# Attention and feed-forward in one kernel: a ring of twelve exponential tiles, a causal triangle of scores, and other borders between stages

## The chip, the cores and the metric

One NeuronCore of a Trainium2 chip runs the whole program. The metric is the device time of one execution in microseconds (us). TensorE is called PE, VectorE DVE, ScalarE ACT, GpSimd POOL and SyncE SP, as in the profile.

## What is computed

Eight sequences of 128 tokens with 512 features go through four layers, each fed by the one before, with the residual sums that the kernel's `xres` holds:

1. a conditional linear layer, whose weight is one of 8, picked for each sequence by an index;
2. causal attention with 32 heads of 16 features, 8 key/value heads and rotary positions (the token budgets of the reference span all 128 tokens, so that only the causal mask is left);
3. a linear layer with a bias and a low-rank adapter that is picked for each sequence (`W`, `lora_As`, `lora_Bs`);
4. a gated feed-forward with 1376 hidden features and 4-bit-like integer weights `(q - 7.5) * scale * 0.005`, each product with a low-rank part.

The core of the attention in the reference, for one sequence:

```python
scores = jnp.einsum('bhqd,bhkd->bhqk', q, k) / math.sqrt(HEAD_DIM)
final = jnp.where(allowed, scores, NEG)      # allowed: k_pos <= q_pos
attn = jax.nn.softmax(final, axis=-1)
out = jnp.einsum('bhqk,bhkd->bhqd', attn, v)
```

## The kernel before

Each engine has a list of instructions written out by hand; semaphores alone set the order between engines. The sequences go in two halves (`i`) of NB = 4 batches (`b`), 512 tokens to a half, with features on the partitions. Products that need more than the PE's fast float format are split into a high and a low part (`..._hi` on ACT by a copy, `..._lo` on POOL or DVE by a subtraction), and `split3` makes three matmuls of 512 columns of one product.

A half runs through these stages: the conditional layer; six projections (`project`: k, four groups of q, v); rotary positions (`rotate` on DVE, `rope_sum` on POOL); the attention; the output projection (`wow`); the second linear layer (`w2`, with `loraA`, `loraBp`); eleven tiles of gate and up; the down projection in six chunks, whose integer weights are made floats half by ACT and half by DVE (`convert`).

The attention keeps the softmax stable in two passes over the scores.

- First pass: `scores` makes queries by keys for four key heads in one bank (a matmul that writes the mask, then one that adds the scores), DVE takes the maximum over the keys (`maxima`), PE turns the maxima (`turn_max`), DVE stores them negated (`store_shift`), and SP copies them by DMA into row 3 and row 67 of `q4` (`load_shift`). The three banks of `S_BANK` are used in turn, and `ORDER` is the list of their uses; the first `FIRST` stand ahead of the loop, and `issue_next` and `read_next` take the next ones.
- Second pass: `scores_turned` makes keys by queries with the shift added, ACT takes the exponential into one of eight `slots`, and POOL zeroes what is above the diagonal with a select. Eight such tiles make a batch. `values(b, c)` and `sums(b, c)` multiply them with v and with ones, c = 0 for the first four tiles and c = 1 for the other four. An exponential waits for the `sums` of the batch before that read its slot.
- The result of a batch is copied out (`evacuate`, ACT), multiplied by the reciprocals of DVE (`normalise`, POOL) and split (`attention_hi`, ACT; `attention_lo`, POOL). For the last batch, DVE multiplies, and ACT and POOL split it in four pieces.

The order of PE in the loop over b is: pair(b,0), two uses of `ORDER`, pair(b,1), two more, values(b-1,1), sums(b-1,1), one use, pair(b,2), two, pair(b,3), two, values(b,0), sums(b,0). `keep_warm` issues matmuls whose result nobody reads.

SP's queue holds in this order: the packing of k and q, `load_shift(0)`, eight loads of the adapters (`load_lora`), in half 0 the weights `gB` and `dB` (line 343), `load_shift(1)` to (3), and `load_w2` (line 326), which waits for the last turned scores. After the loop ACT splits `w2` (line 502) behind the four pieces of the last batch, and POOL's four subtractions (line 638) stand there too.

In the down projection `wait_convert` lets DVE and ACT write weight chunk m once `s_dn` says that the chunk before it in that place was read. `s_dn` rises five times in a half; the wait counts six for a half.

## Time and profile before

| | us |
|---|---|
| runs (three) | 403.96, 404.10, 406.53; median 404.1 |
| the profiled execution, its time | 405.43 |
| the profiled execution, its span (first to last instruction) | 402.6 |
| PE busy | 370.1 (92%) |
| DVE, ACT, POOL busy | 235.7, 157.5, 155.4 |
| mean granted clock of PE | 0.961 of full speed |

The span is what the trace shows; the time holds 2.8 us more around it. A matmul is pipelined, so its listed duration (0.39 us for 512 columns) is longer than the distance to the next one (0.227 us at full clock). Of two matmuls on the upper and the lower 64 rows, and of four on strips of 32 columns, the trace shows that they overlap.

### The profile page before, as it was taken

To read this page: it belongs to the slowest core of one execution; us is meant where nothing else is said; L and a number is where in the kernel's file an instruction comes from. 1 tells how busy PE (TensorE), PEld (TensorE's weight loads), DVE (VectorE), ACT (ScalarE), POOL (GpSimd) and SP (SyncE) were. 2 spreads that over 40 slices of the span, in tenths; PEclk is the share of its full clock that TensorE was granted. 3 is DMA by queue.
4 is the path that set the end of the run, shared out by engine and by line. 5 is a ranking of instruction groups with operands and counts; after the bars stand their busy time and mean duration, and the time that the engine had idled before them with its cause. 6 is when DMAs were issued, how large, how long until landed. Compare 5 with 4: busy or idle time off the path is not lost.

```text
span 402.6 us, 5121 instructions
## 1 busy us (share of the span) xinstructions
PE 370.1 (92%) x1856; PEld 260.0 (65%) x1856; DVE 235.7 (59%) x361; ACT 157.5 (39%) x274; POOL 155.4 (39%) x154
## 2 busy tenths in 40 slices
PE   6999987889989999999999997988899999999893
PEld 2988432223777888887899853422287788888682
DVE  0068685844635579995422777583531548999315
ACT  1256144442633267673002322445331326676200
POOL 6035953566760013324033372457765001424200
PEclk9899989988989999999999998896999999999999
DMA  7953731003213634345084272000502043433002
GB/s 224 409 184 129 264 88 69 3 1 106 87 55 126 241 104 147 115 131 211 0 240 180 78 285 70 15 2 3 209 22 84 0 156 118 145 112 124 0 0 105
DMA packets 21130, 46.72 MB, mean 116 GB/s; under 512 B 2674, under 2 KB 8690, under 8 KB 19826
## 3 DMA queue, kind: packets, MB, share of 16 engines
q1 hardware_dynamic: 18514, 45.28, 32.0%
q10 hardware_dynamic: 2592, 1.13, 1.1%
q8 instruction: 14, 0.23, 0.2%
q14 instruction: 10, 0.08, 0.1%
HBM read 36.31 MB, written 2.10 MB: 95 GB/s over the span
## 4 chain that ended last, share of the span: by engine, by line
PE 72%; DVE 9%; DMA 5%; POOL 5%; issue 3%; ACT 2%; SPq 2%; ACTq 1%; DVEq 0%; POOLq 0%
PE bank L1118 10%; PE bank L1117 10%; PE bank L879 6%; PE bank L880 5%; PE bank L881 5%; PE bank L1147 4%; PE bank L1148 4%; PE bank L1006 4%; PE bank L910 4%; DVE nrm L736 3%; PE bank L996 3%; DMA bias<-in_c_b_dram 3%; PE bank L1122 2%; PE bank L886 2%; PE bank L956 2%
## 5 line engine op out<-in xcount | busy, mean ns | idle before, releaser
L1117 PE MATMUL bank<-arena,wf 128*128 128x512 f32 x176 | 68.5, 389 | 0.0
L1118 PE MATMUL bank<-arena,wf 128*128 128x512 f32 x176 | 68.5, 389 | 0.0
L626 POOL TENSOR_SCALAR_AFFINE_SELECT slots<-slots 128x512 f32<-128x512 f32 x64 | 38.8, 635 | 41.2 <-ACT slots L488 41.1
L488 ACT ACTIVATE slots<-bank 128x512 f32<-128x512 f32 x64 | 33.7, 603 | 47.1 <-PE bank L983 47.0
L716 DVE TENSOR_REDUCE mx<-bank 128x4 f32<-128x512 f32 x64 | 41.0, 682 | 17.2 <-PE bank L960 16.6
L517 ACT ACTIVATE wf<-stage 128x512 fp32r<-128x512 int32 x32 | 20.1, 634 | 57.7 <-PE bank L1122 40.4
L646 POOL TENSOR_TENSOR xc<-slots,xc 128x512 fp32r<-128x512 f32 x8 | 11.0, 1375 | 78.7 <-ACT xc L534 78.7
L736 DVE RECIPROCAL nrm<-bank 128x128 f32<-128x128 f32 x32 | 28.1, 916 | 21.5 <-PE bank L1006 21.5
L1118 PEld LDWEIGHTS bank<-arena,wf 128*128 128x128 f32 x176 | 33.0, 188 | 6.9
L1117 PEld LDWEIGHTS bank<-arena,wf 128*128 128x128 f32 x176 | 33.0, 188 | 6.9
L836 DVE SCALAR_TENSOR_TENSOR slots<-slots 128x512 f32<-128x512 f32 x22 | 32.7, 1485 | 0.8
L646 POOL TENSOR_TENSOR arena<-slots,arena 128x512 fp32r<-128x512 f32 x14 | 19.9, 1424 | 29.6 <-ACT arena L534 29.6
L825 DVE TENSOR_SCALAR wf<-stage 128x512 fp32r<-128x512 int32 x34 | 17.3, 517 | 20.8 <-PE bank L1148 13.6
L983 PE MATMUL bank<-arena,k 64*128 64x512 f32 x64 | 23.5, 526 | 4.3 <-ACT slots L488 2.9
L956 PE MATMUL bank<-maskr 64*128 64x512 f32 x64 | 22.2, 487 | 3.6 <-DVE mx L716 3.4
L983 PEld LDWEIGHTS bank<-arena,k 64*128 64x128 f32 x64 | 10.1, 207 | 23.0 <-ACT slots L488 10.3
L1147 PE MATMUL bank<-arena,wf 128*128 128x512 f32 x56 | 22.2, 397 | 2.8 <-DVE wf L825 2.8
L1006 PE MATMUL bank<-slots,ones 128*32 128x512 f32 x128 | 20.0, 701 | 2.3 <-DVE nrm L736 2.3
L1148 PE MATMUL bank<-arena,wf 128*128 128x512 f32 x56 | 21.8, 390 | 0.0
L996 PE MATMUL bank<-slots,vpad 128*32 128x512 f32 x128 | 20.0, 697 | 2.0 <-POOL slots L626 2.0
L886 PE MATMUL bank<-warm 128*128 128x512 bf16 x64 | 19.5, 442 | 1.1 <-DVE warm L651 1.1
L848 DVE SCALAR_TENSOR_TENSOR slots<-bank,slots 128x512 f32<-128x512 f32 x22 | 15.2, 692 | 7.3 <-ACT slots L542 7.3
(137 smaller groups left out, 774.2 us busy)
## 6 DMA issues: line engine op xcount, KB each, us to landing
stage<-in_gu_q_dram SPq DMA_DIRECT2D x22, 512.0 KB, 3.8
stage<-in_dn_q_dram SPq DMA_DIRECT2D x10, 512.0 KB, 3.2
raw<-in_cond_w_dram SPq DMA_DIRECT2D x4, 1024.0 KB, 8.4
arena<-arena SPq DMA_DIRECT2D x16, 256.0 KB, 2.5
stage<-in_cond_w_dram SPq DMA_DIRECT2D x3, 1024.0 KB, 7.6
arena<-slots SPq DMA_DIRECT2D x8, 256.0 KB, 2.4
stage<-in_c_w_dram SPq DMA_DIRECT2D x2, 1024.0 KB, 4.8
out_dram<-slots SPq DMA_DIRECT2D x8, 256.0 KB, 4.9
```

What stands on the lines that cost most here:

```text
L488: nc.scalar.activation(slots[:, n, :], bank[ST_BANK[(8 * b + n) % 3]][:, :], ACT.Exp, scale=QK_SCALE).then_inc(s_exp, 1)
L626: nc.gpsimd.affine_select(out=p, in_=p, compare_op=ALU.is_ge, fill=0.0, base=0, pattern=[[0, GROUPS], [1, S]], channel_multiplier=-1).then ...
L716: nc.vector.tensor_reduce(mx[:, b % 2, 4 * t:4 * t + 4, j], bank[at][:, :].rearrange("p (g k) -> p g k", g=4), AX_X, ALU.max).then_inc(s_m ...
L736: nc.vector.reciprocal(nrm[:, b % 2, S * j:S * j + S], bank[1][:, S * j:S * j + S]).then_inc(s_rec, 1)
L836: nc.vector.scalar_tensor_tensor(out=u, in0=th, scalar=0.5, in1=u, op0=ALU.mult, op1=ALU.mult).then_inc(s_h, 1)
L983: mm(ps[:, :], k4[rows, g % 4, tokens], q4[rows, g % 4, :, tokens], start=True, stop=True).then_inc(s_ST, 1)
L996: last = mm(bank[0][32 * m:32 * m + 32, :], vpad[:, b, 2 * m + c, :], slots[:, ST_ORDER.index(2 * m + c), :], start=(c == 0), stop=(c == 1 ...
L1006: last = mm(bank[1][32 * m:32 * m + 32, :], ones2[:, c, :], slots[:, ST_ORDER.index(2 * m + c), :], start=(c == 0), stop=(c == 1), tile_po ...
L1117: mm(ps[w][:, :], wt[:, w, k, :], xb[:, 0, k, :], start=(k == 0), stop=False)
L1118: mm(ps[w][:, :], wt[:, w, k, :], xb[:, 1, k, :], start=False, stop=(k == KB - 1))
L1147: mm(bank[4 + o][:, :], wt, hid(n, 0), start=(n == 0), stop=False)
L1148: last = mm(bank[4 + o][:, :], wt, hid(n, 1), start=False, stop=(n == I_TILES - 1))
```

## The change

- The exponentials go to a ring of twelve tiles (`exps`): eight `slots` and four more in memory that holds other weights in that half.
- The first pass makes only what lies under the diagonal, in tiles of 64 queries: two `late` parts (the second 64 queries of two q groups, against 128 keys) and one `early` part (the first 64 queries of all four, against 64 keys), each for two row halves. This makes six tiles for a batch in place of eight. ACT copies q once more into `sp2` in that order (`q_pair`). The shift of a batch goes out in four DMAs in place of two.
- PE's order in the loop: values(b-1,1), sums(b-1,1) and the turn of the maxima stand behind pair(b,0) in place of pair(b,1). After the loop the odd sums of the last batch stand ahead of its values. The first scores stand ahead of the v projection, and two parts ahead of the turns of v.
- POOL normalises at n = 0 in place of 1 and makes the low part at n = 6 in place of 3; ACT makes the high part at n = 3 in place of 2. Of the rotary sums, the last now stands ahead of the second low part of q.
- `load_w2` stands behind `load_lora`, ahead of `load_shift(1)`. ACT splits `w2` ahead of the last batch's pieces; POOL does two subtractions ahead of them and two behind.
- In the output projection the last two groups of k go tile by tile, and so does the last step of the second layer; the adapter's product moves ahead of step 2.
- In the down projection DVE converts chunk 13 ahead of the last `hidden`, chunk 15 ahead of `low_rank(2)`, and `s_dn` is counted by five.
- The mask is three pieces of 128 columns in place of two and is copied by two ACT instructions in place of one.

```diff
-ORDER = [x for b in range(NB) for x in [("scores", 8 * b + n) for n in range(8)] + [("max", b)]]
-FIRST = 13
+PARTS = ("late 0", "late 1", "early")
+ORDER = [x for b in range(NB) for x in [(part, b, r) for part in PARTS for r in range(2)] + [("max", b, 0)]]
+FIRST = 11
 ST_ORDER = [0, 4, 2, 6, 1, 5, 3, 7]
 ON = NB - 1 + GROUPS
 EVACUATE_AT = 4
-NORMALISE_AT = 1
-SPLIT_AT = 2
+SPLIT_AT = 3
+LOW_AT = 6
+RING = 12
...
+            n = s % RING
+            if n < 8:
+                return slots[:, n, :]
+            return (more1 if i else more0)[:, n - 8, :]
...
-                eng.wait_ge(s_dn, i * D_CHUNKS + m - I_TILES - 1)
+                eng.wait_ge(s_dn, i * (D_CHUNKS - 1) + m - I_TILES - 1)
...
-                        sp.dma_start(f(q4[row:row + 1, :, :, S * b:S * b + S]),
-                                     f(shift[4 * GROUPS * r:4 * GROUPS * r + 4 * GROUPS, b % 2, :])
-                                     ).then_inc(s_srow[b % 2], 16)
+                        for h in range(2):
+                            at = 16 * r + 8 * h
+                            sp.dma_start(f(q4[row:row + 1, :, :, S * b + 64 * h:S * b + 64 * h + 64]),
+                                         f(shift[at:at + 8, b % 2, :])).then_inc(s_srow[b % 2], 16)
                 def load_w2():
-                    sp.wait_ge(s_ST, (i + 1) * 8 * NB)
+                    sp.wait_ge(s_cond, (i + 1) * KB)
                     sp.dma_start(stage_flat[:, 0:2048], c2_w).then_inc(s_w2raw, 16)
                 load_shift(0)
                 load_lora()
+                load_w2()
...
+                def q_pair(j):
+                    act.wait_ge(s_qhi, i * GROUPS + j + 1)
+                    nc.scalar.activation(sp2[:, j // 2, :, :, j % 2, :].rearrange("p b h n -> p (b h) n"),
+                                         f(sq[:, j, :]).rearrange("p (b n) -> p b n", b=2 * NB),
+                                         ACT.Copy).then_inc(s_qpair, 1)
                 k_hi()
                 for g in range(4):
                     k_masked(g)
-                for j in range(GROUPS):
-                    q_hi(j)
+                for jp in range(2):
+                    q_hi(2 * jp)
+                    q_hi(2 * jp + 1)
+                    q_pair(2 * jp)
+                    q_pair(2 * jp + 1)
...
+                        s = 8 * b + n
+                        act.wait_ge(s_ST, i * 32 + s + 1)
+                        if s >= RING:
+                            act.wait_ge(s_pused, i * 8 + (s - RING) // 4 + 1)
...
+                act.wait_ge(s_w2raw, i * 16 + 16)
+                act.wait_ge(s_ST, (i + 1) * 8 * NB)
+                for k in range(KB):
+                    nc.scalar.activation(w2[:, 0, k, :], raw_w2[:, k, :], ACT.Copy).then_inc(s_w2hi, 1)
...
-                        if b > 1 and n == NORMALISE_AT:
+                        if b > 1 and n == 0:
                             normalise(b - 2)
-                        if b > 1 and n == SPLIT_AT + 1:
+                        if b > 1 and n == LOW_AT:
                             attention_lo(b - 2)
...
                 normalise(NB - 2)
                 attention_lo(NB - 2)
+                w2_lo(0)
+                w2_lo(1)
...
+                w2_lo(2)
+                w2_lo(3)
...
+                    part, b, r = ORDER[n]
+                    dve.wait_ge(s_S, i * 6 * NB + scores_to(n))
+                    ps = bank[S_BANK[n % 3]][:, :]
+                    if part == "early":
+                        to = mx[:, b % 2, r, 0, :, :].rearrange("p m j -> p j m")
+                        ps = ps.rearrange("p (j m k) -> p j m k", j=2, m=PAIRS)
+                    else:
+                        to = mx[:, b % 2, r, 1, :, PARTS.index(part)]
+                        ps = ps.rearrange("p (m k) -> p m k", m=PAIRS)
+                    nc.vector.tensor_reduce(to, ps, AX_X, ALU.max).then_inc(s_max, 1)
...
+                    if j == 0:
+                        dve.wait_ge(s_vals, i * 8 + 2 * b + 2)
...
+                convert(I_TILES + 2)
                 hidden(I_TILES - 1)
-                for m in range(I_TILES + 2, LATE + I_TILES + 1):
+                for m in range(I_TILES + 3, W_CHUNKS - 1):
                     convert(m)
                 low_rank(2, 0, bank[0])
-                for m in range(LATE + I_TILES + 1, W_CHUNKS):
-                    convert(m)
+                convert(W_CHUNKS - 1)
...
+                    ps = [bank[S_BANK[(n + r) % 3]][:, :] for r in range(2)]
+                    rows = [slice(64 * r, 64 * r + 64) for r in range(2)]
+                    if early:
+                        for r in range(2):
+                            bank_read(n + r)
+                            mm(ps[r], maskd[rows[r], 0, :], maskr[rows[r], 0:1, 0:64].broadcast_to([64, 8, 64]),
+                               start=True, stop=False)
+                        for jp in range(2):
+                            for r in range(2):
+                                last = mm(ps[r][:, 256 * jp:256 * jp + 256],
+                                          sp2[rows[r], jp, b, 0, :, :].rearrange("p j n -> p (j n)"),
+                                          sk[rows[r], :, S * b:S * b + 64], start=False, stop=(jp == 1))
+                                if jp == 1:
+                                    last.then_inc(s_S, 1)
+                    else:
+                        jp = PARTS.index(part)
+                        for r in range(2):
+                            bank_read(n + r)
+                            mm(ps[r], sp2[rows[r], jp, b, 1, :, :].rearrange("p j n -> p (j n)"),
+                               sk[rows[r], :, S * b:S * b + S], start=True, stop=False)
+                        for r in range(2):
+                            mm(ps[r].rearrange("p (m k) -> p m k", m=PAIRS)[:, :, 64:S], maskd[rows[r], 1, :],
+                               maskr[rows[r], 0:1, 64:S].broadcast_to([64, PAIRS, 64]),
+                               start=False, stop=True).then_inc(s_S, 1)
...
                     pair(b, 0)
-                    issue_next(2)
-                    pair(b, 1)
                     issue_next(2)
                     if b:
                         values(b - 1, 1)
                         sums(b - 1, 1)
                     issue_next(1)
+                    pair(b, 1)
+                    issue_next(2)
                     pair(b, 2)
                     issue_next(2)
                     pair(b, 3)
-                    issue_next(2)
                     values(b, 0)
                     sums(b, 0)
+                sums(NB - 1, 1)
...
+                for j in range(2):
                     pe.wait_ge(s_alo, i * ON + NB + j)
                     for o in range(KB):
-                        last = split3(bank[4 + o][:, :], wow[:, 0, j, P * o:P * o + P], wow[:, 1, j, P * o:P * o + P],
-                                      att[:, 0, j, :], att[:, 1, j, :], j == 0, j == GROUPS - 1)
-                        if j == GROUPS - 1:
-                            last.then_inc(s_wo, 1)
+                        project_out(j, o)
+                for o in range(KB):
+                    for j in range(2, GROUPS):
+                        pe.wait_ge(s_alo, i * ON + NB + j)
+                        last = project_out(j, o)
+                    last.then_inc(s_wo, 1)
...
-                    if k == KB - 1:
+                    if k == 2:
+                        pe.wait_ge(s_x1, i * KB + KB)
...
-                    for o in range(KB):
-                        split3(bank[o][:, :], w2[:, 0, k, P * o:P * o + P], w2[:, 1, k, P * o:P * o + P],
-                               x1[:, 0, k, :], x1[:, 1, k, :], k == 0, False)
+                    if k < KB - 1:
+                        for o in range(KB):
+                            second(k, o)
                 pe.wait_ge(s_lblo, i + 1)
-                pe.wait_ge(s_lhs, i * NB + NB)
                 for o in range(KB):
+                    second(KB - 1, o)
+                    if o == 0:
+                        pe.wait_ge(s_lhs, i * NB + NB)
```

## Rows read from the trace of the kernel before

**Rows 1.** The page, busy us, share of the span and instructions of each engine.

```profile
PE 370.1 (92%) x1856; PEld 260.0 (65%) x1856; DVE 235.7 (59%) x361; ACT 157.5 (39%) x274; POOL 155.4 (39%) x154
```

**Rows 2.** Stretches, us: length, busy (count) of PE, PEld, DVE, ACT, POOL; granted clock, DMA share, GB/s.

```profile
80.60:83.90 3.30, 3.25 (x18) 0.47 (x18) 1.30 (x2) 0.30 (x1) 2.25 (x4) 0.59 0.00 0
...
85.70:87.60 1.90, 1.90 (x18) 0.44 (x17) 0.00 (x0) 0.41 (x2) 1.90 (x3) 1.00 0.02 4
...
111.70:115.30 3.60, 3.53 (x9) 2.79 (x10) 1.36 (x1) 2.21 (x4) 3.60 (x3) 0.53 0.00 0
```

**Rows 3.** Groups by line and shape: count | busy us, mean ns | idle before, releaser.

```profile
L716 DVE TENSOR_REDUCE mx<-bank 128x4 f32<-128x512 f32 x64 | 41.0, 682 | 17.2 <-PE bank L960 16.6
...
L638 POOL TENSOR_TENSOR arena<-stage,arena 128x512 fp32r<-128x512 f32 x8 | 11.4, 1461 | 1.9 <-ACT arena L502 1.9
...
L454 ACT ACTIVATE arena<-slots 128x512 fp32r<-128x512 f32 x8 | 5.1, 633 | 9.9 <-POOL slots L583 9.7
```

**Rows 4.** Timeline of both attention loops: start us, us, engine, line, operation, count.

```profile
67.60 0.28 PE L967 MATMUL bank<-eyef,mx 128*32 128x128 f32 x1
...
68.13 1.75 DVE L736 RECIPROCAL nrm<-bank 128x128 f32<-128x128 f32 x2
...
78.00 0.28 PE L967 MATMUL bank<-eyef,mx 128*32 128x128 f32 x1
...
78.83 2.08 ACT L488 ACTIVATE slots<-bank 128x512 f32<-128x512 f32 x4
...
79.86 2.99 POOL L626 TENSOR_SCALAR_AFFINE_SELECT slots<-slots 128x512 f32<-128x512 f32 x5
...
271.46 0.28 PE L967 MATMUL bank<-eyef,mx 128*32 128x128 f32 x1
```

**Rows 5.** SP's queue and the shift: timeline, landing of L320's DMAs, landing of w2.

```profile
49.97 1.24 SPq L320 DMA_DIRECT2D arena<-shift  x2
...
58.13 0.37 SPq L343 DMA_DIRECT2D stage<-in_gB_dram  x1
...
59.02 1.18 SPq L320 DMA_DIRECT2D arena<-shift  x2
...
63.34 0.50 PE L983 MATMUL bank<-arena,k 64*128 64x512 f32 x2 [1.29 <-DMA arena<-shift]
...
250.97 0.38 SPq L313 DMA_DIRECT2D loraB<-in_c_B_dram  x1
...
DMA to landing us min/median/max: 1.8/1.8/3.8
...
stage<-in_c_w_dram SPq DMA_DIRECT2D x2, 1024.0 KB, 4.8
```

**Rows 6.** Timeline from the last select to the low-rank matmuls, both halves.

```profile
93.17 1.27 POOL L609 TENSOR_TENSOR nrm<-pv,nrm 128x512 f32<-128x512 f32 x1
...
111.77 0.66 PE L879 MATMUL bank<-arena 128*128 128x512 f32 x1 [1.89 <-POOL arena L642]
...
129.26 0.47 PE L1103 MATMUL bank<-arena,guA 128*128 128x512 f32 x1 [0.30 <-DVE arena L809]
...
286.39 1.28 POOL L609 TENSOR_TENSOR nrm<-pv,nrm 128x512 f32<-128x512 f32 x1
...
319.16 0.50 PE L1103 MATMUL bank<-arena,guA 128*128 128x512 f32 x1 [0.21 <-DVE arena L809]
```

**Rows 7.** Down projection: DVE's line 836 (ns min/median/max), and the timeline.

```profile
L836 DVE SCALAR_TENSOR_TENSOR slots<-slots x22: 691/1661/1666, 144.6 to 373.5; 128x512 f32<-128x512 f32 x22
...
183.70 3.16 POOL L646 TENSOR_TENSOR arena<-slots,arena 128x512 fp32r<-128x512 f32 x2 [1.29 <-ACT arena L534]
...
185.77 0.49 PE L1147 MATMUL bank<-arena,wf 128*128 128x512 f32 x1 [0.48 <-DVE wf L825]
...
394.79 0.50 PE L1147 MATMUL bank<-arena,wf 128*128 128x512 f32 x1 [0.59 <-DVE wf L825]
...
397.17 2.72 DVE L869 SCALAR_TENSOR_TENSOR slots<-bank,scale,slots 128x512 f32<-128x512 f32 x4
```

139 lines of the change are left out of this document (68 added, 71 removed).

## The prediction

> **What bounds the kernel now.** I read the page's list of engines first: TensorE (PE) is busy for 92% of the span, so every wait of PE is on the path, and so is every stretch at the lower clock [rows 1]. Two stretches of the timeline show what half speed costs: where the granted clock is near 0.5 to 0.6 (mostly 1.2 GHz), nine 512-column matmuls take 3.6 us; at 1.00 (2.4 GHz) the columns go twice as fast [rows 2]. Then the groups by line: projections and feed-forward run matmul behind matmul, so I look for gains only where PE waits: the two attention loops, the border to the second linear layer, the end of the down projection, and the end of the program. In each I followed the timeline to the wait that ends last.
>
> I write T0, T1, T2 for the ends of sums(0,1), sums(1,1), sums(2,1). turn_max stands right behind each, so its start marks it: T0 = 67.60, T1 = 78.00 in half 0, T1 = 271.46 in half 1 [rows 4]. S is the end of the last select, where normalise(2) starts: 93.17 and 286.39 [rows 6]. From T0 to T1 VectorE (DVE) sets the pace: the shift and two reciprocals follow sums, maxima stand between them and the next two, and sums(1,0) waits for all four [rows 4]. From T1 to S ScalarE (ACT) and GpSimd (POOL) hand tiles on one by one (exponential every 0.52 us, select every 0.60) [rows 4]: 15.17 us in half 0, 14.93 in half 1.
>
> **First shift.** maxima() costs 0.682 us and runs six times for a batch instead of eight: 1.36 us less DVE time for each of eight batches [rows 3]. Late tile 0 now waits for two q_pair copies (ACT, 0.63 us each, as the q_hi copy of the same size [rows 3]); late tile 1 waits for q_hi(3) and two more copies. I work out late tile 1 at 45.6, the six maxima done at about 48.3, and shift(0) stored at 49.0 against 49.97 [rows 5]: 0.95 us earlier. But it goes out as four DMAs instead of two, 0.6 us of SP each [rows 5], and lands 1.8 us behind the last issue: 52.65, and the loop starts at 52.7 as before. The projection for v waits 1.1 us behind issue(0); what reads it (vT, the turns) has time until the first values(). Cost nothing; without that cover it is 1.1.
>
> **Shift(1), the wait that ends last in both loops.** SP's queue holds, in order: shift(0), eight lora loads, now also w2's 1 MB, in half 0 gB and dB, then shift(1). Before, gB went out at 58.13, shift(1) at 59.02, and PE waited for it until 63.34; a shift with nothing ahead of it lands in 1.8 us, this one took 3.8, just behind dB [rows 5]. So transfers queued ahead hold it. That trace agrees with the Trainium skill, "DMA: Bandwidth & Descriptors", section on queues, rings and completion order: each DMA engine consumes a ring's descriptors in order. Half 0 after: two more shift issues less the earlier start (+0.25) and w2's own issue (+0.4) put gB at +0.65; w2 takes 4.8 us to land, 3.0 more than a small one [rows 5], of which 0.45 lies ahead of gB: 63.34 + 0.65 + 2.55 = 66.5. Half 1: the last lora issue ended at 251.35 [rows 5], now 251.6; w2 lands at 256.4, the shift just behind it at 256.8. Bounds: with no hindrance by w2 64.0 and 255.65.
>
> PE is ready long before: turn_max(1) now stands ahead of pair(0,1), and the b = 0 round takes 6.8 us, to 59.5 and about 253. So PE idles 7 and 4 us. After idle of only 1.89 us at the border to w2 the clock fell and nine matmuls ran at half speed, 1.9 us lost [rows 2, 6]. I charge 1.8 us in each half (bounds 0 and 2.6, the whole of what follows at double time). Then pair(1,0), two early tiles, values(0,1), sums(0,1): 0.34 + 0.45 + 0.9 + 0.9 = 2.6. T0 = 66.5 + 4.4 = 70.9.
>
> **T0 to T1.** DVE after T0: shift 0.6, two reciprocals 1.75, two maxima 1.3, two reciprocals 1.75: sums(1,0) starts at T0 + 5.45. Then sums 0.9, pair 0.35, early tiles 0.45, values(1,1) 0.9, sums(1,1) 0.9: 8.95 against 10.40. T1 is 79.85 in half 0 (**+1.85**) and 256.8 + 4.4 + 8.95 = 270.15 in half 1 (**-1.3**).
>
> **T1 to S.** The ring of twelve relaxes a wait that no longer ends last: only pair(b,0) is issued ahead of values(b-1,1), so exponentials 2 to 7 of a batch start after T. From T1: pair(2,1) at 0.22, exponential 2 done at 1.27, attention_hi, 3 at 2.4, evacuate, 4 to 7 from 2.95 to 5.03. POOL: select 3 to 3.05, 4 and 5 to 4.7, attention_lo (1.27, as normalise [rows 6]) to 5.95, 6 and 7 to 7.15. Normalising at n == 0 falls in POOL's idle time and costs nothing there; without that cover 1.27. values(2,1) and sums(2,1) end at 9.05, and the last batch, without turn_max, needs 6.95: 16.0, plus 0.3 for stretches at half speed as in 80.6 to 83.9 [rows 2]: 16.3 against 15.17 and 14.93: **+1.1** and **+1.4**. Floor: POOL's 14 selects and 3 other steps back to back, 12.2, plus its first wait, 13.0.
>
> **S to the first gate/up low-rank matmul.** Before 129.26 - 93.17 = 36.1 and 319.16 - 286.39 = 32.8 [rows 6]. In half 0 this holds 1.89 us of wait for POOL, which was splitting w2, and the slow matmuls behind it. After: the w2 copies of ACT and two of POOL's four w2 steps (1.46 each [rows 3]) stand ahead of the last batch's split. POOL: normalise 1.3, wait for attention_hi, attention_lo to 3.3, w2_lo twice to 6.2, first split to 6.65. PE starts on wo at S + 6.75. The stall goes, and the start comes later. From there 104 matmuls at 0.227 us and 2.4 us of lora, nothing waiting (x1(0) is split at S + 16.5, needed at S + 17.65; the last k goes tile by tile, so bias and split lie under it): 26.0. With 0.3 for the clock: 33.05, **-3.0** and **+0.3**. The odd sums ahead of the values only start DVE's reciprocals 0.9 earlier, and POOL is late anyway.
>
> **Down projection and end.** convert(13) of DVE goes ahead of hidden(10), but PE waits for ACT's half too, and that stands behind hidden_hi(10), so behind hidden(10). In the trace hidden(10)'s last operation ran in 0.69 us because it started just ahead of POOL at 183.70; the median of that line is 1.66, beside POOL [rows 7]. Moved 0.45 later it starts behind POOL: ends 185.7, ACT's copy and convert 1.3, PE at 187.05 against 185.77: **+1.3** (bounds -0.3 and +1.6). Half 1: the mended count of s_dn takes away the wait for chunk 1, but hidden(10) is slowed in the same way, and the two cancel: **0** (bounds -1.0 and +0.4). This is what the skill's page "SBUF — State Buffer", section "Who interferes with whom", says: the pair of ports is taken for a whole instruction by the one that starts first; without that rule half 0 would be at +0.2. At the end of half 1 convert(16) no longer waits for chunk 4: PE's wait of 0.59 ahead of 394.79 goes (0.75 from where the matmul could have begun), and the four adds of L864 no longer sit behind it, so L869 follows PE at once instead of at 397.17 [rows 7]: 0.75 + 1.75 = **-2.5**. Half 0 had no such wait. The split copy of the masks delays the constants' DMAs: **+0.2** (bounds 0 and 0.6).
>
> **Sum.** Half 0: 1.85 + 1.1 - 3.0 + 1.3 + 0.2 = +1.45. Half 1: -1.3 + 1.4 + 0.3 - 2.5 = -2.1. Together -0.65 on the profiled execution's 405.43: 404.8. The median of the runs is 1.33 below that execution, so I forecast **403.5**.
>
> **Rivals.** (1) w2's load doesn't hold the shift, and the clock stays up: 2.5 + 1.15 + 3.6 less, of which about 1.5 comes back as DVE and POOL waits: 397.7. For it: 8 KB on a few engines; against it: the 3.8 us landing. (2) The ring does let ACT and POOL run through, T1 to S is near the 13.0 floor: 3 less in each half, 397.5. Against it: PE's order. (3) Slower: PE, with a fifth less score work and the same waits, stays at 1.2 GHz in the rounds b = 2 and 3. Values and sums took 3.2 us in such a stretch and 1.9 at full clock [rows 2]; four such pairs and the tail's matmuls, 6 us more than I charged: 409.5. It decides if PE's idle time per round passes what it is now. For it: [rows 2]; against it: the first loop's rounds b = 1 ran at full clock. (4) The change does nothing: 404.1, inside my own case.
>
> **Chances.** A measurement of this kernel can tell about 1%. Forecast 0.50 (400 to 408), rivals 1 and 2 together 0.32, rival 3 0.18. So faster 0.32, same 0.50, slower 0.18. The range 397.5 to 409 takes in rivals 1 and 2 at their values and most of 3.
>
> **What would show it.** PE waits for the shift at pair(1,0), until about 66.5 in half 0; T0 to T1 is 9.0; T1 to S 16; wo starts 6.7 behind S, on POOL; no wait at the first matmul on w2; chunk 2 of the down projection starts on ACT; L869 starts within 0.7 of chunk 5. I am wrong if the shift lands before PE wants it, or if POOL never idles from T1 to S.

## The result and the profile after

The kernel after runs in **405.34 us** (median of 12 runs, 403.60 to 407.17), the kernel before in 403.44 (12 runs, 400.67 to 406.53): ratio **1.0062**, 95% interval 1.0038 to 1.0087. I had forecast 403.5, slightly faster. It is slower by about two microseconds. That is less than the 1% that I called the limit of one measurement, but the interval of the ratio lies wholly above 1. Three profiles used below (e5, e6, e17) are of executions 1.5 to 1.9% above the fastest of their kernel, so that a figure that only one of them gives carries less weight. The profiled execution has a span of 404.6 us and took 406.28; before it was 402.6 and 405.43.

The first lines are the engines' busy times of the kernel after (they answer to [rows 1] and, for line 762, to [rows 3]):

```profile
PE 359.1 (89%) x1828; PEld 257.9 (64%) x1828; DVE 224.0 (55%) x345; ACT 161.5 (40%) x283; POOL 153.4 (38%) x154
...
L762 DVE TENSOR_REDUCE mx<-bank 128x4 f32<-128x512 f32 (+1 forms) x48 | 30.6, 678 | 30.0 <-PE bank L1009 21.2
```

The work did shrink: PE has 11.0 us less to do, DVE 11.7, and 48 maxima stand where 64 stood. None of it shows in the end time. PE's waits say where it went (columns: who waited for whom, total us, times, longest):

```profile
PE bank L1045 <- DMA arena<-shift: 10.5, 4, 4.4
...
PE bank L927 <- POOL xc L676: 3.5, 2, 2.0
PE bank L1224 <- DVE wf L873: 3.2, 2, 1.6
```

Line 1045 is the turned scores. Before, they had waited 1.29 us for a shift in the whole program [rows 5]; now it is 10.5 us. The timeline around the two first pairs of each half, and the marks T0, T1, S and the later milestones (columns: start, duration, engine, line, operation, idle time ahead):

```profile
49.31 0.27 PE L1029 MATMUL bank<-eyef,mx 128*32 128x128 f32 x1 [0.81 <-DVE mx L762]
...
54.30 0.80 PE L1045 MATMUL bank<-arena,k 64*128 64x512 f32 x2 [1.81 <-DMA arena<-shift]
...
68.86 0.80 PE L1045 MATMUL bank<-arena,k 64*128 64x512 f32 x2 [4.41 <-DMA arena<-shift]
...
74.01 0.31 PE L1029 MATMUL bank<-eyef,mx 128*32 128x128 f32 x1
...
82.92 0.28 PE L1029 MATMUL bank<-eyef,mx 128*32 128x128 f32 x1
...
99.21 1.28 POOL L644 TENSOR_TENSOR nrm<-pv,nrm 128x512 f32<-128x512 f32 x1
...
105.51 0.47 PE L927 MATMUL bank<-xc,wow 128*128 128x512 f32 x1 [2.02 <-POOL xc L676]
...
131.82 0.39 PE L1180 MATMUL bank<-arena,guA 128*128 128x512 f32 x1
...
186.39 1.66 DVE L884 SCALAR_TENSOR_TENSOR slots<-slots 128x512 f32<-128x512 f32 x1
...
189.33 0.47 PE L1224 MATMUL bank<-arena,wf 128*128 128x512 f32 x1 [1.59 <-DVE wf L873]
...
250.14 0.50 PE L1045 MATMUL bank<-arena,k 64*128 64x512 f32 x2 [1.71 <-DMA arena<-shift]
...
261.89 0.79 PE L1045 MATMUL bank<-arena,k 64*128 64x512 f32 x2 [2.58 <-DMA arena<-shift]
...
399.11 2.73 DVE L917 SCALAR_TENSOR_TENSOR slots<-bank,scale,slots 128x512 f32<-128x512 f32 x4 [2.05 <-PE bank L1225]
```

Each stretch as the change of its length, after less before, in us, beside the forecast:

```
stretch                                half 0  forecast    half 1  forecast
start to the first projection           +0.85    +0.2          -        -
first projection to turn of shift(0)    -0.90    -0.95      -0.92    -0.95
turn of shift(0) to pair(0,0)           +1.66    +0.95      +0.70    +0.95
pair(0,0) to T0                         +4.80    +3.3       +1.81    +0.15
T0 to T1                                -1.49    -1.45      -1.52    -1.45
T1 to S                                 +1.12    +1.1       +1.46    +1.4
S to gate/up low-rank                   -3.48    -3.0       -0.24    +0.3
low-rank to chunk 2 of down             +1.00    +1.3       -0.26     0
chunk 2 of down to the end                0       0         -2.56    -2.5
```

(The forecast gives one shift per loop; its lead of 0.95 at the turn and its loss to pair(0,0) are set apart here.) The span grew by 2.0 where the sum was -0.65. The rows behind the third and fourth lines hold what went wrong: SP's queue in half 0 of the kernel after.

```profile
49.07 0.61 SPq L328 DMA_DIRECT2D arena<-slots  x1
49.92 3.11 SPq L345 DMA_DIRECT2D arena<-shift  x4
54.54 0.36 SPq L334 DMA_DIRECT2D loraA<-in_c_A_dram  x1
...
60.64 0.41 SPq L350 DMA_DIRECT2D stage<-in_c_w_dram  x1
61.16 0.37 SPq L367 DMA_DIRECT2D stage<-in_gB_dram  x1
...
62.05 2.95 SPq L345 DMA_DIRECT2D arena<-shift  x4
```

gB is issued at 61.16 where it was 58.13 [rows 5], not at 58.13 + 0.65. Of these 3.03 us, 0.85 is the later start of the whole half. The other 2.18 are: shift(0) leaves 0.90 sooner, counted from the first projection; its four issues take 3.11 us instead of 1.24; the first lora load follows the last of them by 1.51 (53.03 to 54.54) instead of 0.81; and w2's own issue takes 0.5. The first lora load also waits for the last packing, now issued at 49.07, but that hardly counts here: e8 below has the packing at its old place (47.10) and a gap of 1.31. Then shift(1) lands 8.2 us behind the issue of w2 (60.64 to 68.86).

### The profile page after: what moved, and what is told of

Same layout as the page of the kernel before. It is cut to its first block, busy times and chain, and to the rows that moved or that the text cites. A ratio compares the mean times of both kernels' runs of the same rounds, so it can differ in the third digit from the quotient of the medians.

```text
span 404.6 us, 5072 instructions
## 1 busy us (share of the span) xinstructions
PE 359.1 (89%) x1828; PEld 257.9 (64%) x1828; DVE 224.0 (55%) x345; ACT 161.5 (40%) x283; POOL 153.4 (38%) x154
## 4 chain that ended last, share of the span: by engine, by line
PE 65%; DMA 7%; DVE 7%; POOL 6%; SPq 5%; issue 5%; ACT 3%; ACTq 1%; DVEq 0%
PE bank L1194 10%; PE bank L1195 10%; PE bank L927 6%; PE bank L929 6%; PE bank L928 6%; PE bank L958 4%; PE bank L1224 3%; PE bank L1225 3%; PE bank L1069 3%; PE bank L1058 3%; DMA bias<-in_c_b_dram 3%; PE bank L1199 2%; DMA arena<-shift 2%; SPq L345 2%; DVE nrm L780 2%
## 5 line engine op out<-in xcount | busy, mean ns | idle before, releaser
L762 DVE TENSOR_REDUCE mx<-bank 128x4 f32<-128x512 f32 (+1 forms) x48 | 30.6, 678 | 30.0 <-PE bank L1009 21.2
L522 ACT ACTIVATE slots<-bank 128x512 f32<-128x512 f32 x48 | 26.3, 603 | 39.2 <-PE bank L1045 39.2
L661 POOL TENSOR_SCALAR_AFFINE_SELECT slots<-slots 128x512 f32<-128x512 f32 x48 | 29.4, 634 | 25.7 <-ACT slots L522 25.3
L1045 PE MATMUL bank<-arena,k 64*128 64x512 f32 x64 | 23.9, 554 | 16.5 <-DMA arena<-shift 10.5
L884 DVE SCALAR_TENSOR_TENSOR slots<-slots 128x512 f32<-128x512 f32 x22 | 34.6, 1574 | 0.8
L686 POOL TENSOR_TENSOR arena<-slots,arena 128x512 fp32r<-128x512 f32 x14 | 19.0, 1356 | 32.2 <-ACT arena L569 32.2
L873 DVE TENSOR_SCALAR wf<-stage 128x512 fp32r<-128x512 int32 x34 | 14.1, 418 | 21.6 <-PE bank L1225 14.5
L927 PE MATMUL bank<-xc,projw 128*128 128x512 f32 x48 | 19.1, 398 | 1.0 <-DVE xc L720 1.0
L896 DVE SCALAR_TENSOR_TENSOR slots<-bank,slots 128x512 f32<-128x512 f32 x22 | 15.2, 692 | 7.3 <-ACT slots L577 7.3
L928 PE MATMUL bank<-xc,projw 128*128 128x512 f32 x48 | 18.7, 390 | 0.0
L929 PE MATMUL bank<-xc,projw 128*128 128x512 f32 x48 | 18.7, 389 | 0.0
L1069 PE MATMUL bank<-slots,ones 128*32 128x512 f32 x96 | 17.0, 791 | 1.8 <-POOL slots L661 1.8
```

What stands on the lines that cost most here:

```text
L686: nc.gpsimd.tensor_tensor(hid(n, 1), slots[:, U_SLOT[n % 4], :], f(hid(n, 0)), ALU.subtract).then_inc(s_hlo, 1)
L762: nc.vector.tensor_reduce(to, ps, AX_X, ALU.max).then_inc(s_max, 1)
L884: nc.vector.scalar_tensor_tensor(out=u, in0=th, scalar=0.5, in1=u, op0=ALU.mult, op1=ALU.mult).then_inc(s_h, 1)
L927: mm(ps, whi, xhi, start=start, stop=False)
L928: mm(ps, whi, xlo, start=False, stop=False)
L929: return mm(ps, wlo, xhi, start=False, stop=stop)
```

## Experiments

All times are medians; each ratio is against runs of the kernel before on the same chip, in brackets its 95% interval. "Before" had medians of 402.84, 401.51, 403.20, 402.09 and 402.27 us in the five groups of runs. The change of time from one kernel to another is given between medians; where the two stand in different groups, part of it belongs to the groups, and the ratios are the safer comparison. The kernel after was itself measured in a group of its own, beside 403.44.

```
kernel            what                                        us      ratio
e1_w2_late        after, w2 behind the last shift           399.20   0.9922 [0.9895, 0.9949]
e3_pieces_first   after, POOL's w2 steps behind the pieces  402.30   1.0017 [0.9986, 1.0049]
e4_convert_after  after, convert(13) behind hidden(10)      403.86   1.0048 [1.0017, 1.0078]
e5_before_w2_early before, w2 ahead of shift(1)             407.34   1.0112 [1.0063, 1.0160]
e7_three          after with e1, e3, e4                     394.48   0.9866 [0.9818, 0.9915]
e8_before_four    before, four DMAs a shift                 405.14   1.0143 [1.0085, 1.0202]
e6_before_count   before, count of s_dn mended              399.68   0.9936 [0.9890, 0.9983]
e9_act_half       e7, half of shift(0) by ACT               395.30   0.9874 [0.9827, 0.9922]
e13_after_shift1  after, shift(1) ahead of the lora loads   404.11   1.0080 [1.0045, 1.0115]
e11_shift1        e7, shift(1) ahead of the lora loads      391.29   0.9789 [0.9732, 0.9845]
e10_shift1        e11 and e9's edit                         390.21   0.9744 [0.9688, 0.9799]
e12_ring          e11, pair(b,1) ahead of the values        388.45   0.9685 [0.9623, 0.9747]
e15_before_both   before, edits of e5 and e8                412.70   1.0327 [1.0247, 1.0406]
e14_all           e12 and e9's edit                         384.69   0.9603 [0.9534, 0.9673]
e16_order         e9, sum 3 again behind q_lo(1)            393.33   0.9782 [0.9728, 0.9837]
e17_shift2        e14, shift(2) ahead of gB, dB             385.68   0.9589 [0.9536, 0.9643]
```

**e1: w2's load away from the shifts.**

```
-                load_w2()
                 if i:
                     for b in range(1, NB):
                         load_shift(b)
+                    load_w2()
```

(and in the other branch the same, behind the loop that stores the shifts)

> The changed kernel with one edit: load_w2 stands behind the last load_shift of a half again (its wait stays on the conditional layer). Theory A (w2's 1 MB, queued ahead of shift(1), holds PE at pair(1,0), and the idle time costs clock on top): PE waits there 2.5 to 3 us less in half 0 and 1 to 2 less in half 1, the rest of the loop moves with it, 3 to 5 us less than the changed kernel's 405.3, so 400.5 to 402.5, a ratio to the kernel before near 0.995 to 0.999. Theory B (what delays shift(1) is SP's issue time and the packing of q, not the transfer): less than 1 us, ratio 1.004 to 1.006.

Measured 399.20, 6.1 less than after (5.6 by the ratios), more than the 3 to 5 that I had expected. The same stretch of SP and PE, with the last piece of the chain between them (columns of the chain: start, duration, what):

```profile
60.62 0.37 SPq L367 DMA_DIRECT2D stage<-in_gB_dram  x1
...
61.51 2.96 SPq L345 DMA_DIRECT2D arena<-shift  x4
...
63.79 1.98 DMA arena<-shift
...
65.81 0.50 PE L1046 MATMUL bank<-arena,k 64*128 64x512 f32 x2 [0.93 <-DMA arena<-shift]
...
68.56 0.28 PE L1030 MATMUL bank<-eyef,mx 128*32 128x128 f32 x1
```

In the kernel after that last piece is

```profile
64.33 4.49 DMA arena<-shift
```

The issue lies 0.54 us apart, the landing 3.05: w2's load costs 2.5 us of landing. gB, issued just behind w2, took 6.3 us to land in the kernel after and 4.0 without w2 ahead. And the gain goes on after the landing: from pair(1,0) to T0 the kernel after takes 5.15 us, this one 2.75. The windows from pair(1,0) to T0, after and then e1, show why (columns: stretch, its length, busy time of PE with its instructions, and of the others; then the granted clock, the share of DMA and GB/s):

```profile
68.80:74.30 5.50, 5.44 (x27) 1.92 (x27) 1.29 (x2) 1.08 (x2) 1.22 (x2) 0.52 0.01 1
```
```profile
65.80:68.80 3.00, 2.99 (x27) 1.22 (x27) 1.29 (x2) 1.08 (x2) 1.22 (x2) 1.00 0.01 3
```

The same 27 matmuls run at a granted clock of 0.52 (close to the 1.2 GHz level) behind a wait of 4.41 us and at 1.00 (2.4 GHz) behind one of 0.93. The fall came during the wait: in the kernel after the granted clock read 1.00 from 65 to 66 us and 0.50 from 68 to 69. So a late transfer was paid nearly twice: 3.05 in the landing, 2.4 in the clock, 5.45 at T0 (74.01 to 68.56). Reckoned from the first projection it is 5.05 in half 0 and 3.1 in half 1.

**e5, e8, e15: the suspects put into the kernel before.** e5 moves load_w2 (with its wait on s_cond) ahead of load_shift(1); e15 is both edits; e8 is (the counts that wait for these DMAs are doubled as well):

```
-                        sp.dma_start(f(q4[row:row + 1, :, :, S * b:S * b + S]), <16 partitions of shift>)
+                        for h in range(2):
+                            sp.dma_start(f(q4[row:row + 1, 2 * h:2 * h + 2, :, S * b:S * b + S]), <8 partitions>)
```

> The kernel before with one edit: load_w2 ahead of load_shift(1), as the change has it, nothing else. Theory A (the transfer alone holds the shift): PE waits at pair(1,0) about 2.5 us longer in half 0 and 0.5 to 2 in half 1, with some clock lost; 2 to 5 us slower, ratio 1.005 to 1.012. Theory B: within 1 us, ratio 0.998 to 1.002.

> The kernel before, each shift stored by four DMAs of 8 partitions and not by two of 16 (the same bytes to the same places, segments of 512 bytes as before). Theory F, each issue of SP costs 0.6 to 0.7 us and the last one sets the landing: pair(0,0) 1.2 to 1.6 us later in both halves, pair(1,0) 2.5 to 3 later in half 0 and less in half 1, where it had no wait; together 404.8 to 407.5 against 403. Rival G, the late pair(0,0) of the kernel after comes from the order of the packing (POOL's sum 3 ahead of q_lo(1)) and issues are hidden: pair(0,0) where it was, 403 within 0.5.

> The kernel before with both suspects together and nothing else of the change: w2's load ahead of shift(1), and each shift by four DMAs. Theory A+F: w2 is issued 1.4 us later than with its edit alone, since shift(0) takes four issues, and the shift lands behind it: pair(0,0) at 54.3, pair(1,0) at 67.6 to 68.9, as in the kernel after (54.30 and 68.86); time the sum of both, 409 to 411 where before has 403. Rival, something else of the change (the packing order, the column-wise maxima ahead) makes 1 us or more of the late pair(1,0): it comes at 66.5 to 67.2, and the time is at most 408.

The first two pairs of half 0, in the order e5 (pair(1,0) alone), e8, e15:

```profile
66.17 0.79 PE L982 MATMUL bank<-arena,k 64*128 64x512 f32 x2 [3.97 <-DMA arena<-shift]
```
```profile
54.39 0.50 PE L984 MATMUL bank<-arena,k 64*128 64x512 f32 x2 [1.36 <-DMA arena<-shift]
...
65.78 0.50 PE L984 MATMUL bank<-arena,k 64*128 64x512 f32 x2 [1.19 <-DMA arena<-shift]
```
```profile
53.77 0.50 PE L983 MATMUL bank<-arena,k 64*128 64x512 f32 x2 [1.37 <-DMA arena<-shift]
...
67.86 0.50 PE L983 MATMUL bank<-arena,k 64*128 64x512 f32 x2 [3.98 <-DMA arena<-shift]
```

Against the kernel before (pair(0,0) 3.33 us behind its turn, pair(1,0) at 63.34), e8 has pair(0,0) 4.77 behind its turn, +1.44, and e5 has pair(1,0) at 66.17, +2.8, of which 0.7 is that gB leaves later. In half 1 e8's pair(0,0) is only 0.53 later, not the 1.2 to 1.6 expected. Rival G of e8 falls: nothing of POOL's order was changed there. SP's queue in e8 shows what the four issues do to the lora loads (line 322 is the shift, 311 the first lora load):

```profile
50.23 2.90 SPq L322 DMA_DIRECT2D arena<-shift  x4
54.44 0.36 SPq L311 DMA_DIRECT2D loraA<-in_c_A_dram  x1
```

The load is 28.34 us behind the first projection, against 27.85 in the kernel after and 26.18 before. With both edits, in e15, pair(1,0) starts 42.40 us behind the first projection; in the kernel after it is 42.17, before 37.50. The two suspects alone therefore make the whole delay of pair(1,0), as theory A+F has it; the same holds in half 1 (39.63 in e15, 39.20 after). In time they cost 4.5 and 3.6 us alone and 10.6 together, where I had expected 6 to 8 for both; the intervals of the ratios (1.0112, 1.0143, 1.0327) leave room for a plain sum. If the pieces add, the rest of the change is then worth some 10 us (ratio 1.0327 against 1.0062), and these two edges ate it; no run has the change without both.

**e3, e4, e7: the waits at the output projection and at the down projection.** e3 moves POOL's w2_lo(0) and w2_lo(1) behind the four pieces; e4 puts convert(13) of DVE behind hidden(10) again; e7 has both and e1's edit.

> The changed kernel with POOL's four w2 subtractions all behind the last batch's four pieces, as they stood before. Theory A (two subtractions ahead of the pieces put off the output projection, and as w2 is loaded and copied early the four still end before x1 is needed): wo starts 1.2 to 2.4 us sooner behind the last select in each half, no wait ahead of the first matmul on w2, 2 to 4 us less in all, ratio 0.997 to 1.001. Theory B (the subtractions behind the pieces push the split of x1 late again): PE waits 1 to 2 us ahead of w2, clock falls, no gain, ratio 1.004 to 1.008.

> The changed kernel with DVE's convert of chunk 13 behind the last hidden again, the count of the semaphore left as mended. Theory A (the move puts the last operation of hidden behind POOL's start, which slows it from 0.69 to 1.66 us, and ACT's half of the chunk waits for it): PE's wait ahead of chunk 2 falls from 1.59 to about 0.5 us in both halves, 2 us less, ratio 1.000 to 1.003. Theory B (ACT's chain is late for another reason): the wait stays, ratio 1.005 to 1.007.

> The kernel after, with the three edits of the earlier runs together: w2's load behind the last shift, POOL's four w2 steps behind the four pieces, convert(13) behind hidden(10). Alone they gave 399.2, 402.3 and 403.9 against 405.3, that is -6.1, -3.0 and -1.5. Theory A, the three act in separate stretches (turn 1 to turn 2; the last select to the output projection; gate/up to down): the gains add, 394.7, with no wait over 1.0 us ahead of pair(1,0), none over 0.6 ahead of the output projection, 0.5 ahead of chunk 2 of down. Rival: POOL's w2 steps are now late for the w2 product, which starts with a wait of 1.5 to 2 us and a fallen clock as in the kernel before; then 397 to 398.

PE's waits for POOL's pieces and for the converts, e3's (pieces) and then e7's (both):

```profile
PE bank L925 <- POOL xc L674: 0.6, 1, 0.6
```
```profile
PE bank L1223 <- DVE wf L872: 1.0, 2, 0.5
...
PE bank L926 <- POOL xc L675: 0.2, 1, 0.2
```

e3 gained 3.0 and e4 1.5 between medians, 1.8 and 0.6 by the ratios, whose intervals overlap with that of the kernel after; what shows the two gains is the profile. All three edits together give 394.48 where their sum had promised 394.7 (by the ratios 8.0 promised, 7.9 measured). One forecast of e7 missed: pair(1,0) of half 0 still waited 2.53 us, where I had expected no wait over 1.0. From S to the output projection e3 takes 4.90 and 4.81 us in the two halves against 6.30 and 6.20, and w2's product doesn't wait afterwards, so the two split steps of w2 ahead of the pieces were pure delay. In e4 the stretch from low-rank to chunk 2 is 1.1 shorter than after in both halves, which is the forecast's +1.3 taken back: the last operation of hidden(10) starts at 184.97, just ahead of POOL's at 185.08, and takes 0.69.

**e6: the count of s_dn alone.** The diff is the line `eng.wait_ge(s_dn, i * (D_CHUNKS - 1) + m - I_TILES - 1)` in the kernel before.

> The kernel before with the one-line mend of the count of s_dn (i * (D_CHUNKS - 1)), nothing else. My forecast gave this mend the end of the second half, -2.5, and the wait ahead of chunk 2 of the second half (1.71 before, 0.48 in the first half), 1.2: 399.3 to 400.5 against 403, the last adds right behind PE. Rival: the end of the kernel after came 2.6 sooner for another reason (the layout of the last converts, which this kernel doesn't change): 402 to 403.

```profile
394.10 2.73 DVE L869 SCALAR_TENSOR_TENSOR slots<-bank,scale,slots 128x512 f32<-128x512 f32 x4 [2.05 <-PE bank L1148]
```

Measured 1.8 us less (0.2 to 1.1% by the interval), where I had expected 2.5 to 3.7. In the profile low-rank to chunk 2 of half 1 is 1.23 shorter, chunk 2 to the end 1.93; the final adds follow PE, as in the kernel after. The mend is real, and it makes the whole of the forecast's 2.5 for the end: the adds of L869 start 17.64 us behind chunk 2, where they started 20.24 before and 17.62 in the kernel after. This execution then took 6.1 us from there to its end, against 5.4 before and 5.5 after, with DVE's adds as long as before (2.73), so the 0.6 lies behind them.

**e13, e11: shift(1) ahead of the lora loads.**

```
                 load_shift(0)
+                load_shift(1)
                 load_lora()
```

> The kernel after, with shift(1) stored ahead of the four pairs of lora loads and everything behind them; w2's load stays where the change put it. Theory A, what delays pair(1,0) is the row of loads that stands ahead of shift(1) on SP's queue (in the kernel after the last of its DMAs lands 8.2 us behind the issue of w2's load): the last issue comes 2.9 us behind the store of shift(1) and lands 2 us later, so pair(1,0) at about 5.5 us behind turn 1: 62.9 against 68.86, and 258 against 261.9; 395 to 397. Rival, the landing is slow by itself (segments of 256 bytes, 4.4 us whatever is ahead): pair(1,0) no sooner than 65.5, gain of the issues alone, 400 to 402.

> The three edits of the last call (394.5) and shift(1) ahead of the lora loads. Theory A: pair(1,0) at turn 1 + 5.5, 62.4 against 65.5 and 251.9 against 254.1: -3.1 and -2.2, 389. Rival: the lora loads and the residents behind them, 4.5 us later, become late for their converts and hold the low-rank product: 392 to 395.

e13 came out 7 to 9 us above what I expected, and is the most telling miss. T0 came at 65.35 instead of 74.01, and then:

```profile
66.61 0.41 SPq L350 DMA_DIRECT2D stage<-in_c_w_dram  x1
...
75.18 0.50 PE L1046 MATMUL bank<-arena,k 64*128 64x512 f32 x2 [3.62 <-DMA arena<-shift]
```

That is pair(2,0) now, 8.6 us behind w2's issue just as pair(1,0) was 8.2 behind it. T0 to T1 took 14.20 us against 8.91, and in half 1 10.27 against 8.88. With w2 still in the queue, moving one shift ahead of it hands most of its delay to the next: 404.11 against 405.34, and by the ratios (1.0080 and 1.0062) nothing gained at all. In e11, where w2 stands behind them all, the same edit is worth 3.2 us (5.3 expected), and no wait for a shift is left but the one at pair(0,0).

**e9, e16, e10: what holds the lora loads.** e9 lets ACT's queue issue two of the four DMAs of shift(0):

```
+                act.wait_ge(s_shift, i * NB + 1)
+                for r in range(2):
+                    act.dma_start(f(q4[64 * r + 3:64 * r + 4, :, :, 64:128]), f(shift[16 * r + 8:16 * r + 16, 0, :])).then_inc(s_srow[0], 16)
```

e16 adds POOL's old order (`q_lo(1)` ahead of `rope_sum(3)`), e10 has e9's edit with shift(1) ahead of the lora loads.

> The three edits, and two of the four DMAs of shift(0) issued by ACT's queue beside SP's two (ACT waits for the shift there, with nothing behind it that could start sooner). Theory F, the issues in a row set the landing of shift(0): pair(0,0) 1.2 to 1.4 us sooner in each half and the lora loads as much, so pair(1,0) too: 2 to 2.8 less than the three edits alone, 392 to 393. Rival G, the last packing's landing holds pair(0,0): no change in half 0. Rival H, small DMAs of two queues land late behind one another: pair(0,0) at most 0.5 sooner.

> The kernel with the three edits and half of shift(0) by ACT (395.3), and POOL's sum 3 again behind q_lo(1). There pair(0,0) came 0.9 to 1.2 sooner, and pair(1,0) no sooner, with the first lora load at 54.11 although SP's own two issues were over at 51.08. Theory P: the lora loads wait for the last packing, issued at 48.56 (47.30 in the kernel before) since q_lo(1) stands behind sum 3. In the old order it is issued 0.6 to 1.2 sooner, the lora loads and pair(1,0) with it: 0.6 to 1.2 in each half, 393 to 394. Rival: sum 3, now 0.65 later, makes q_hi(3) and with it the late tiles, turn(0) and shift(0) later by as much: pair(0,0) later by 0.6 and nothing won, 395 to 396.

> As the one before (the three edits, shift(1) ahead of the lora loads), and half of shift(0) issued by ACT. With the lora loads alone behind it, the 0.9 to 1.2 us that pair(0,0) won then were lost in the wait ahead of pair(1,0), since that landed with the loads. With shift(1) ahead of them the gain should be kept: 1.5 to 2.2 less than the kernel without ACT's half. Rival: turn 1 waits for DVE's maxima, which pair(0,0) doesn't hold: no gain.

SP's queue in e9, then in e16:

```profile
48.56 0.62 SPq L328 DMA_DIRECT2D arena<-slots  x1
49.42 1.66 SPq L345 DMA_DIRECT2D arena<-shift  x2
54.11 0.35 SPq L334 DMA_DIRECT2D loraA<-in_c_A_dram  x1
...
65.57 0.79 PE L1048 MATMUL bank<-arena,k 64*128 64x512 f32 x2 [3.69 <-DMA arena<-shift]
```
```profile
47.26 0.61 SPq L328 DMA_DIRECT2D arena<-slots  x1
50.09 1.66 SPq L345 DMA_DIRECT2D arena<-shift  x2
53.07 0.35 SPq L334 DMA_DIRECT2D loraA<-in_c_A_dram  x1
...
64.47 0.50 PE L1048 MATMUL bank<-arena,k 64*128 64x512 f32 x2 [1.81 <-DMA arena<-shift]
```

In e9 pair(0,0) did come 1.05 and 1.17 us sooner in the two halves (counted from the first projection), but the time did not fall (395.30 against e7's 394.48, where 392 to 393 was expected): SP was free at 51.08 and issued the first lora load only at 54.11, since `load_lora` waits for the last packing. Issued 1.3 us sooner in e16 it lets that load out 1.0 sooner, and in half 0 pair(1,0) comes 1.1 sooner, as theory P has it; the time falls by 2.0. In half 1 pair(1,0) doesn't come sooner (37.12 us behind the first projection against 36.50); there the first lora load follows SP's last shift issue by 1.91 in both kernels, so the packing holds nothing. The two intervals overlap a little and stand in different groups, so how much of the 2.0 is POOL's order stays open. In the kernel after the packing is covered by the four issues of shift(0), over at 53.03: the gap behind them is 1.51 us in half 0 and 1.68 in half 1, and in e8, which has the old order, 1.31 and 1.68. It counts for 0.2 us at most there and shows only once the issues are shortened. e10, 1.1 less than e11 with overlapping intervals, is no proof by itself.

**e12, e14, e17: the ring put to use, and all together.** e12 moves `pair(b, 1)` from behind sums(b-1,1) to ahead of values(b-1,1).

> The three edits, shift(1) ahead of the lora loads, and on PE pair(b,1) issued ahead of values(b-1,1) and not behind sums(b-1,1), so that four of a batch's eight exponentials can run into the ring of twelve while PE still waits for the selects of the batch before. My forecast said that the ring relaxes a wait that isn't last because only pair(b,0) stands ahead: then two more exponentials and selects per batch lie ahead of the turn, 1.2 to 1.4 us a batch over three batches of each half: T1 to the last select's end 13.5 to 14 against 16.3, 4 to 7 us less than without it. Rival: DVE's reciprocals and maxima set the round, no gain; or exponentials 2 and 3 now stand ahead of the evacuation on ACT and hold values(b,0): slower by 1 to 2.

> All that gained, together: the three edits, shift(1) ahead of the lora loads, pair(b,1) ahead of the values (388.5 without the rest of this), and half of shift(0) by ACT (-1.1 when added to the kernel without the reordered pairs): 387.4 if they add. Rival: with the pairs reordered the second half's turn 1 to turn 2 is already 1.7 us longer, bound by DVE and ACT, and an earlier pair(0,0) gives nothing: 388.5.

> All that gained (384.7), and in half 0 shift(2) ahead of gB's and dB's loads. There pair(2,0) waited 2.19 us for shift(2), which landed 5.9 us behind dB's issue, and turn 2 to turn 3 took 13.05 against 9.71 in the kernel whose shift(2) was in time; theory A: that wait and the slow matmuls behind it go, 3 us less, 381 to 382. Rival: POOL or ACT, idle in that wait, become the bound, and the residents, 10 us later, hold the low-rank products: 384 to 386.

T1 to S in e11, then in e12, half 0 and half 1:

```profile
76.40:92.80 16.40, 13.24 (x67) 3.48 (x63) 6.97 (x9) 9.17 (x18) 12.24 (x18) 0.82 0.19 65
```
```profile
76.00:89.20 13.20, 9.75 (x65) 2.57 (x61) 6.97 (x9) 7.35 (x15) 11.20 (x16) 1.00 0.22 81
260.90:275.80 14.90, 11.37 (x65) 2.86 (x61) 6.97 (x9) 7.47 (x15) 11.27 (x17) 0.89 0.38 143
```

The stretch falls from 16.4 to 13.2 in half 0, within 0.2 of the floor of 13.0 worked out in the prediction from POOL's steps, and from 15.8 to 14.9 in half 1, where T0 to T1 grew from 8.9 to 10.6 and took back more than that. S comes 3.0 sooner behind the first projection in half 0 and 1.1 later in half 1. The whole is 2.8 less, below the 4 to 7 expected. In the kernel after, with PE's order as it is, the ring was there and the stretch was 1.1 to 1.5 us *longer* than before. But pair(b,1) stood ahead of values(b-1,1) in the kernel before too, with eight slots, and the stretch took 15.2 and 14.9 us there. The change gave that place up, and e12 gives it back. Against the kernel before, e12 gains 2.0 us of this stretch in half 0 and nothing in half 1. How much of it is the ring's, and how much comes from the six tiles of the first pass, no run shows. e14 is the fastest, 384.69, 4% below before; it beat its expectation of 387.4. The longest wait for a shift that is left there is 2.19 us, for shift(2) behind gB and dB. e17 took that wait away and won nothing (385.68): T0 to T1 fell from 13.05 to 10.6, but T0 came 2.6 later behind the first projection and T1 to the output projection took 19.7 against 18.1. Most of the 2.6 is the clock: from pair(0,0) to T0 the same 65 matmuls take 13.6 us at a mean granted clock of 0.63, against 11.2 at 0.85 in e14 and 12.5 at 0.73 in e12. Why the clock differs there the runs don't show, and the second theory of its expectation is not shown either.

## Why the prediction was wrong

**The step that failed is the path of the shifts through SP's queue**: the +0.25 that dates the loads ahead of shift(1), and with it the "Cost nothing" of shift(0).

"Cost nothing" for shift(0). I had it stored at 49.0 and landed at 52.65. The turn did come 0.90 earlier counted from the first projection, but four issues took 3.11 us and not 2.4 (677 ns each at the median, 580 before), and the lead went into them: pair(0,0) waited 1.81 and started 0.76 later behind the first projection than before. e8 prices the four DMAs by themselves at +1.44 in half 0 and +0.53 in half 1 and, through what queues behind them, 3.6 us of time.

The loads behind shift(0). The forecast counted two more issues less the earlier start, +0.25. Counted from the first projection, the first lora load came 1.67 later in half 0 and 1.76 in half 1. In half 0 the lead of 0.90 was there, but the issues took 1.87 more and not 1.2, and the gap from the last issue to the first lora load grew by 0.70 (1.51 against 0.81), for which the sum had no term. e8 has that gap too, so the four issues bring it; by what path, the runs don't show. The last packing, 0.92 later behind the first projection than before, had no term either; here it counts for 0.2 at most.

Shift(1) at 66.5 and 256.8. The mechanism was right (the 1 MB of w2 ahead delays a landing) and in half 0 so was its size, forecast 2.55 behind gB, measured 2.5 by e1 and 2.1 by e5. What was off is the point from which it counted: gB's issue at 61.16, not 58.78. So 68.86 instead of 66.5 in half 0, of which 0.85 is the later start; behind the first projection 42.17 instead of 40.66. In half 1 it is 39.20 instead of 37.64: the lora loads ended 0.95 later than forecast, and from there to pair(1,0) it took 5.8 and not 5.2. The clock's term, 1.8, was 2.4 and 1.5 (5.15 and 4.29 from pair(1,0) to T0 against 2.75 in e1), inside its bounds. Together T0 is 2.3 later than forecast in half 0 and 1.45 in half 1; +0.65 more at the constants, which the other kernels do not bear out (first projection of the kernels made from after at 25.5 to 26.7, from before at 25.5 to 26.1). The other terms came out 1.7 us better than forecast in sum. So it is in part luck that the time lies within 2 us of the forecast: the misses named here make 4.35 together.

**What held.** T0 to T1 (8.91 and 8.88 against 8.95), T1 to S (16.29 and 16.39 against 16.3), the start of the output projection (S + 6.30 and S + 6.20 against 6.75), the stall at w2 gone (-3.48 against -3.0), chunk 2 of down (+1.0 against +1.3) and the end (-2.56 against -2.5, the reason shown by e6). For chunk 2 the reason held too: the last operation of hidden(10) starts at 186.39 behind POOL's 186.16 and takes 1.66 instead of 0.69 [rows 7], and e4 takes it back. Here the trace agrees with the Trainium skill, "SBUF — State Buffer", "Who interferes with whom", by which the order of issue decides which of the two engines holds up the other.

**The rivals.** The first (w2 does not hold the shift) is wrong as a statement on the kernel after, but its price was good: 397.7 for a kernel without the hold, 399.2 measured in e1. The second (the ring lets ACT and POOL run through) did not come in the kernel after, T1 to S 16.3; e12 shows that it can once PE's order is changed, in half 0. The third (the clock stays low in the later rounds) did not come: from T0 to T1 the granted clock was 0.99 and from T1 to S 0.90 in half 0, and 1.00 and 0.83 in half 1. The windows of half 0:

```profile
74.00:82.90 8.90, 7.39 (x59) 2.84 (x55) 7.19 (x11) 4.73 (x9) 6.13 (x9) 0.99 0.02 5
82.90:99.20 16.30, 12.17 (x67) 3.42 (x63) 6.97 (x9) 9.17 (x18) 12.18 (x17) 0.90 0.01 2
```

The landing order fits the Trainium skill, "DMA: Bandwidth & Descriptors", section on queues, rings and completion order, by which a transfer's semaphore write lands only after every earlier write of its DMA engine. Here a shift of four DMAs of 4 KB came no sooner than the loads ahead of it: w2's landed 5.1 us behind its issue, at 261.2 in half 1, and pair(1,0) started at 261.89; in half 0 gB landed at 67.5 and pair(1,0) started at 68.86.

## What to carry to other kernels

Date every DMA of the queue, not only the one that is changed, by what its issues cost in the trace: an extra issue and a bulk load moved ahead each shift all that follows, a later packing does once nothing else covers it, and the one small transfer that the tensor engine waits for pays for all of them, and then again in the clock. Keep bulk loads whose use is far off behind the small ones whose use is near; when the wait moves to the next small transfer instead of going (e13, half 0), the bulk load is the cause and the order of the small ones isn't. Here a larger buffer ring came with a gain only once the producer's instructions stood early enough in the issuing engine's order to fill it.

## What the hardware showed that I had not expected

The issue of a shift's DMA on SP cost 580 ns at the median for 16 partitions with segments of 512 bytes, 635 ns for 8 partitions of the same segments (e15), and 677 ns for 8 partitions with segments of 256 bytes; halving a DMA doesn't halve its issue, it adds one:

```profile
L345 SPq DMA_DIRECT2D arena<-shift x32: 677/677/885, 49.9 to 277.8; - x32
```
```profile
L322 SPq DMA_DIRECT2D arena<-shift x32: 634/635/802, 49.6 to 283.5; - x32
```

A load of 1 MB ahead in the queue held small transfers to 8.2 us behind its own issue in half 0 and 5.7 in half 1 (256.14 to 261.89), where gB and dB do not follow it. And the lower clock outlasts the wait: behind 4.41 us of idleness the 27 matmuls up to T0, 5.4 us of work, ran at a mean granted clock of 0.52, and behind 0.93 us the same 27 ran at 1.00.
